# The last two batches of an attention and expert kernel: order of the sums, engine of the normalise, size of the stores

## Chip, core and metric

The kernel runs on one core of one Trainium2 chip. The metric is the device time of one execution in microseconds (us), the median of several runs.

## What is computed

The input is 16 batches of 512 tokens with 128 features, all float32. First comes single-head attention with a projection, a residual addition and a layer norm. Then every token goes two ways: to the one expert of eight that its gate prefers (a gelu network of 128, 512 and 128 features, with limited capacity), and through a shared residual network of the same shape. Both results are mixed by two coefficients, the residual is added, and a last layer norm follows. Cut to what matters here:

```python
h = jax.nn.gelu(jnp.einsum('ecm,emi->eci', dispatched, inter_w) + inter_b[:, None, :])
expert_out = jnp.einsum('eci,eim->ecm', h, output_w) + output_b[:, None, :]
moe_out = jnp.einsum('sec,ecm->sm', combine, expert_out)
rh = jax.nn.gelu(attn_out @ res_inter_w + res_inter_b)
res_mlp_out = rh @ res_output_w + res_output_b
coef = jax.nn.softmax(attn_out @ res_coef, axis=-1)
out = res_mlp_out * coef[:, :1] + moe_out * coef[:, 1:]
out = out + residual
x = _layernorm(x + out)        # (x - mean) / sqrt(var + 1e-5), per token
```

## The kernel before

The program has three stages, each written as one instruction stream per engine: attention with the gate, the experts, and the residual network with the final sum. The streams are unrolled, and the engines meet through semaphores only. The change touches the third stage (`residual`), which starts at about 335 us.

A batch there is 128 partitions times J = 4 token blocks of 128 features. NB is 16, so the last two batches are 14 and 15. For batch b:

- TensorE computes the residual network's first half (`res_up`, lines 157 to 159, four chunks), ScalarE the gelus (`res_gelu`, line 164), and TensorE the second half (`res_down`, line 178) into one PSUM bank of four blocks. For batch 15 the second half is done block by block into four banks (`last_down`, lines 187 and 189), each with a count of its own on the semaphore `last_done`.
- ScalarE scales the residual rows (`weigh`, line 1185) into `y0`. Batch b - 1 is weighed behind the second gelu of batch b, and batch 15 behind everything.
- VectorE adds the second half's result from PSUM, times a coefficient, to `y0`, giving `y1` (`first`, line 1233); then the experts' rows, which SyncE loads four batches ahead (`load_moe`, line 1296), times the other coefficient, to `y1`, giving `y2` (`second`, line 1241). Then come the row statistics (`end`, line 1267), four small operations for the moments (lines 44 to 50), the mean (line 1270) and the variance (line 1273). For batch 15 the order of the two sums is turned already: `last_first` (line 1250) adds the experts' rows, `last_second` (line 1258) the blocks from PSUM, and `end` comes behind all four blocks.
- GpSimd raises the variance to the power -1/2 (`factor`, line 1208) and normalises (`norm`, line 1215, four operations per batch).
- SyncE stores a batch in one transfer of 256 KB (line 1307), in order, and at the end waits for all stores (line 1310). Then every engine drains and meets the others at the closing barrier (line 1361).

VectorE's stream, written out by hand, is in its last steps: the two sums and the statistics of batch 13; the first sum of 14, the first of 15, the second of 14 with its statistics; the second of 15 with its statistics. `wait(...)` leaves a wait out where its count is not positive. `KEPT` and `EARLY` are batches done ahead in the earlier stages.

Of the kernel before, what the change touches and what calls it, by code (L numbers as in the profile page):

```python
# [9 lines left out]
ALU = mybir.AluOpType  # L10
# [8 lines left out]
def build(nc, x_tok, x_T, w_attn, b_proj, small, inter_w, output_w, res_w, res_out_w, res_out_b, consts, tokens,  # L19
# [4 lines left out]
    NB, T, D = x_tok.shape  # L24
    J = T // P
# [26 lines left out]
    with ExitStack() as ctx:  # L52
# [3 lines left out]
        def sem(name):  # L56
            return ctx.enter_context(nc.semaphore(name))
# [36 lines left out]
        coef_all = sb("coef_all", [P, NB, J, 4])  # L94

        psum = [ctx.enter_context(nc.psum_tensor(f"bank{i}", [P, 512], F32)) for i in range(8)]
# [28 lines left out]
        out2_done = sem("out2_done")  # L125
        last_done = sem("last_done")
# [3 lines left out]
        y1_ready = sem("y1_ready")  # L130

        def wait(eng, s, n):

            if not isinstance(n, int) or n > 0:
                eng.wait_ge(s, n)
# [998 lines left out]
        def residual():  # L1134
            st2 = sb("st2", [P, J, 6])
            mom2 = sb("mom2", [P, J, 3])
            mean2 = sb("mean2", [P, 2, J])
# [11 lines left out]
            rs2_ready = sem("rs2_ready")  # L1149
            res_ready = sem("res_ready")  # L1150
            stored = [sem(f"stored{i}") for i in range(2)]
            moe_v = moe_dram.rearrange("(b p j) d -> p b (j d)", p=P, j=J)
            out_v = out.rearrange("b (p j) d -> p b (j d)", j=J)

# [26 lines left out]
            def scalar(act):  # L1181
                def weigh(b, u):
                    wait(act, y1_ready, J * (b - 1))
                    for j in range(J):
                        act.activation(y0[:, u, j], rows[:, b, j, 0:D], ACT.Copy, scale=coef_all[:, b, j, 3:4])\
                            .then_inc(y0_ready, 1)

                def step(b, u, k):
                    for c in range(IC):
                        if late(b):  # L1190
                            res_gelu(act, b, u, c)
                        if c == 1:
                            weigh(b - 1, 1 - u)
                    if late(b + 2):
                        res_high(act, b + 2, u)

                act.wait_ge(s_ready, NB)
                for b in range(EARLY):
                    weigh(b, b % 2)
                res_high(act, EARLY + 2, EARLY % 2)  # L1200
                for b in range(EARLY + 1, NB + 1):
                    step(b, b % 2, b % 4)

            def gpsimd(po):
                def factor(b, u):
                    po.wait_ge(ve2_ready, b + 1)
                    wait(po, res_ready, J * (b - 1))
                    po.tensor_tensor(rs2[:, u], ve2[:, u], expo[:, 0:J], ALU.pow).then_inc(rs2_ready, 1)  # L1208

                def norm(b, u):  # L1210
                    po.wait_ge(mean2_ready, b + 1)
                    po.wait_ge(rs2_ready, b + 1)
                    wait(po, stored[u], (b // 2) * 16)
                    for j in range(J):
                        po.tensor_scalar(res[:, u, j], y2[:, u, j], mean2[:, u, j:j + 1], rs2[:, u, j:j + 1],  # L1215
                                         ALU.subtract, ALU.mult).then_inc(res_ready, 1)

                for b in range(NB):
                    factor(b, b % 2)
                    norm(b, b % 2)  # L1220

            def vector(ve):
                def first(b, k):
                    if b < KEPT:
                        r = r_early[:, b]
                        ve.wait_ge(r_kept, b + 1)
                    else:
                        r = psum[4 + k]
                        ve.wait_ge(out2_done, b + 1)
                    ve.wait_ge(y0_ready, J * (b + 1))  # L1230
                    wait(ve, y2_ready, J * (b - 3))
                    for j in range(J):
                        ve.scalar_tensor_tensor(y1[:, k, j], r[:, j * D:(j + 1) * D], coef_all[:, b, j, 0:1],
                                                y0[:, b % 2, j], ALU.mult, ALU.add).then_inc(y1_ready, 1)

                def second(b, u, k):
                    ve.wait_ge(moe_loaded[k], (b // 4 + 1) * 16)
                    wait(ve, res_ready, J * (b - 1))
                    for j in range(J):
                        ve.wait_ge(y1_ready, J * b + j + 1)  # L1240
                        ve.scalar_tensor_tensor(y2[:, u, j], moe[:, k, j], coef_all[:, b, j, 2:3], y1[:, k, j],
                                                ALU.mult, ALU.add).then_inc(y2_ready, 1)
                    end(b, u)

                def last_first(b, u, k):
                    ve.wait_ge(y0_ready, J * (b + 1))
                    ve.wait_ge(moe_loaded[k], (b // 4 + 1) * 16)
                    wait(ve, y2_ready, J * (b - 3))
                    for j in range(J):
                        ve.scalar_tensor_tensor(y1[:, k, j], moe[:, k, j], coef_all[:, b, j, 2:3], y0[:, u, j],  # L1250
                                                ALU.mult, ALU.add).then_inc(y1_ready, 1)

                def last_second(b, u, k):
                    wait(ve, res_ready, J * (b - 1))
                    for j in range(J):
                        ve.wait_ge(y1_ready, J * b + j + 1)
                        ve.wait_ge(last_done, j + 1)
                        ve.scalar_tensor_tensor(y2[:, u, j], psum[j][:, 0:D],
                                                coef_all[:, b, j, 0:1], y1[:, k, j],
                                                ALU.mult, ALU.add).then_inc(y2_ready, 1)  # L1260
                    end(b, u)

                def end(b, u):
                    wait(ve, mean2_ready, b)
                    for j in range(J):
                        ve.wait_ge(y2_ready, J * b + j + 1)
                        ve.bn_stats(st2[:, j], y2[:, u, j]).then_inc(st2_ready, 1)
                    ve.wait_ge(st2_ready, J * (b + 1))
                    moments(ve, st2, mom2, var2, mom2_step, MS * b)
                    ve.tensor_scalar(mean2[:, u], mom2[:, :, 0], 0.5, None, ALU.mult).then_inc(mean2_ready, 1)  # L1270
                    ve.wait_ge(mom2_step, MS * b + MS)
                    wait(ve, rs2_ready, b - 1)
                    ve.tensor_scalar(ve2[:, u], var2[:], LN_EPS, None, ALU.add).then_inc(ve2_ready, 1)

                def step(b, u, k):
                    if late(b + 1) and b > EARLY + 1:
                        res_low(ve, b + 1, 1 - u)
                    if b <= NB:
                        first(b - 2, (k - 2) % 4)
                    if b == NB:  # L1280
                        last_first(NB - 1, 1 - u, (k - 1) % 4)
                    for q in range(ended(b - 1), ended(b)):
                        if q < NB - 1:
                            second(q, q % 2, q % 4)
                        else:
                            last_second(q, q % 2, q % 4)

                for b in range(EARLY):
                    first(b, b)
                res_low(ve, EARLY + 2, EARLY % 2)  # L1290
                for b in range(EARLY + 2, NB + 2):
                    step(b, b % 2, b % 4)
            def sync(sp):
                def load_moe(b):
                    wait(sp, y2_ready, J * (b - 3))
                    sp.dma_start(moe[:, b % 4].rearrange("p j d -> p (j d)"), moe_v[:, b])\
                        .then_inc(moe_loaded[b % 4], 16)

                for k in range(2):
                    sp.wait_ge(e_stored[k], 16 * J * NT // 2)  # L1300
                for b in range(4):
                    load_moe(b)
                for b in range(NB):
                    if b + 4 < NB:
                        load_moe(b + 4)
                    sp.wait_ge(res_ready, J * (b + 1))
                    sp.dma_start(out_v[:, b:b + 1], res[:, b % 2].rearrange("p j d -> p (j d)"))\
                        .then_inc(stored[b % 2], 16)
                for k in range(2):
                    sp.wait_ge(stored[k], 16 * NB // 2)  # L1310

            return sync, tensor, scalar, vector, gpsimd

# [122 lines left out]
```

## Time and profile before

| | us |
|---|---|
| median of 3 runs (lowest, highest) | 437.84 (436.46, 438.17) |
| the profiled execution | 436.64 |
| its span, first to last instruction | 434.5 |
| TensorE busy in the span | 402.9 (93%) |
| VectorE busy | 324.6 (75%) |
| ScalarE busy | 302.0 (70%) |
| GpSimd busy | 289.3 (67%) |

The profile is of one execution, so its times are compared with its own 436.64; what lies around the span is 2.14 us. Busy shares are over the whole span and mix the three stages. In the rows below, PE is TensorE, DVE is VectorE, ACT is ScalarE, POOL is GpSimd and SP is SyncE; a q behind a name is the engine's instruction queue. "x4" is four instructions merged into one row, whose duration is from the first start to the last end. A bracket gives the idle time of the engine ahead of the row, and what ended it.

### The profile page before, as it was taken

The page shows a single profiled execution, that of the slowest core. Times are in us where ns is not written, and L with a number is a line of the kernel's source. Part 1 is how long each engine was busy: PE and PEld are TensorE (multiplying, and loading weights), DVE is VectorE, ACT ScalarE, POOL GpSimd, SP SyncE. Part 2 cuts the span into 40 slices and gives each one's busy share as a digit, 9 for nine tenths or more (in the row PEclk, how much of TensorE's full clock was granted, in tenths as well). Part 3 has the DMA queues.
Part 4 walks back from the last instruction along what each step waited for, and adds up shares of the span by engine and source line. Part 5 has one row for each costly group of instructions (what it writes and reads, how often), then busy time and mean ns, then how long its engine had stood idle before and what let it go on. Part 6 is the DMA issues. An engine that isn't in the chain of part 4 may idle for free. (4 is left out here: it accounts for less than half of the span.)

```text
span 434.5 us, 8178 instructions
## 1 busy us (share of the span) xinstructions
PE 402.9 (93%) x2365; PEld 321.8 (74%) x2365; DVE 324.6 (75%) x1141; ACT 302.0 (70%) x614; POOL 289.3 (67%) x300
## 2 busy tenths in 40 slices
PE   4699999999999999988999999999999999999950
PEld 3567767777777777765887888888877899999950
DVE  4655777778887777776418999999993688988760
ACT  2467777887777777777657788788776967657620
POOL 3415578887777777775550476666667479999864
PEclk9999999999999999999999999999999999999985
DMA  5645133444111111400023242333111232343201
GB/s 188 248 147 176 48 112 136 141 158 155 64 62 55 55 32 31 127 6 8 8 58 121 81 107 86 90 110 101 54 37 38 82 95 97 111 135 97 87 36 48
DMA packets 26514, 39.42 MB, mean 91 GB/s; under 512 B 4656, under 2 KB 9905, under 8 KB 26470
## 3 DMA queue, kind: packets, MB, share of 16 engines
q1 hardware_dynamic: 21412, 34.35, 24.3%
q0 software_dynamic: 4096, 4.08, 3.2%
q10 hardware_dynamic: 962, 0.47, 0.4%
q8 instruction: 19, 0.31, 0.3%
q14 instruction: 25, 0.20, 0.1%
HBM read 22.10 MB, written 21.23 MB: 100 GB/s over the span
## 5 line engine op out<-in xcount | busy, mean ns | idle before, releaser
L1068 POOL DMA_INDIRECT moe_dram<-e_out,s_in x64 | 66.8, 1044 | 52.4 <-ACT e_out L1017 36.3
L213 POOL DMA_INDIRECT slots_dram<-rows,slot_all x64 | 63.3, 989 | 39.4 <-DVE slot_all L658 24.8
L178 PEld LDWEIGHTS bank<-res_out,h 128*128 128x128 f32 x480 | 62.1, 191 | 5.0 <-ACT h L164 0.3
L178 PE MATMUL bank<-res_out,h 128*128 128x128 f32 x480 | 62.8, 275 | 0.1
L164 ACT ACTIVATE h<-bank,vecs 128x512 f32<-128x512 f32 x64 | 43.1, 684 | 27.8 <-PE bank L159 27.8
L375 PE MATMUL bank<-probT,x_in 128*128 128x512 f32 x128 | 57.8, 593 | 0.8 <-issue 0.8
L512 ACT ACTIVATE prob<-bank,nmax 128x512 f32<-128x512 f32 x64 | 43.9, 688 | 18.1 <-DVE nmax L619 18.1
L1215 POOL TENSOR_SCALAR res<-y,mean,rs 128x128 f32<-128x128 f32 x64 | 54.3, 860 | 2.7 <-issue 2.3
L1006 ACT ACTIVATE h<-bank,vecs 128x512 f32<-128x512 f32 x64 | 43.9, 689 | 14.5 <-PE bank L957 8.3
L619 DVE TENSOR_REDUCE nmax<-bank 128x1 f32<-128x512 f32 x64 | 43.8, 690 | 6.5 <-PE bank L366 6.5
L1109 DVE TENSOR_TENSOR hL<-h,hH 128x512 fp32r<-128x512 f32 x64 | 45.9, 717 | 2.2
L375 PEld LDWEIGHTS bank<-probT,x_in 128*128 128x128 f32 x128 | 24.0, 189 | 24.7 <-issue 23.5
L538 ACT ACTIVATE probT<-bank 128x512 f32<-128x512 f32 x64 | 34.6, 595 | 10.8 <-PE bank L416 10.2
L416 PE MATMUL bank<-cst,prob 128*128 128x128 f32 x256 | 33.8, 275 | 2.1 <-ACT probT L538 2.1
L843 POOL TENSOR_TENSOR xtL<-xt_in,xtH 128x512 fp32r<-128x512 f32 x16 | 20.3, 1270 | 19.5 <-ACT xtH L499 19.5
L157 PE MATMUL bank<-xH,resH 128*128 128x512 f32 x64 | 30.0, 468 | 1.7 <-DVE xL L150 1.7
L416 PEld LDWEIGHTS bank<-cst,prob 128*128 128x128 f32 x256 | 29.4, 146 | 2.8 <-issue 2.6
L364 PE MATMUL bank<-xtH,zH 128*128 128x512 f32 x64 | 27.5, 430 | 1.8 <-DVE zL L613 1.8
L1107 DVE CAST hH<-h 128x512 fp32r<-128x512 f32 x64 | 29.1, 455 | 0.0
L955 PE MATMUL bank<-sH,wiH 128*128 128x512 f32 x64 | 27.6, 431 | 0.5 <-DVE sL L1102 0.5
L518 ACT ACTIVATE rows<-r,nb,rs 128x128 f32<-128x128 f32 x64 | 26.2, 479 | 1.2 <-DVE nb L626 1.2
L860 POOL TENSOR_TENSOR rs<-vq,expo 128x8 f32<-128x8 f32 x16 | 26.2, 1640 | 0.0
(158 smaller groups left out, 1017.6 us busy)
## 6 DMA issues: line engine op xcount, KB each, us to landing
slots_dram<-empty_t SPq DMA_DIRECT2D x4, 1056.0 KB, 6.6
s_in<-slots_dram SPq DMA_DIRECT2D x16, 264.0 KB, 2.7
xt_in<-x_T SPq DMA_DIRECT2D x16, 256.0 KB, 2.8
x_in<-x_tok SPq DMA_DIRECT2D x16, 256.0 KB, 2.6
moe_dram<-zero_t SPq DMA_DIRECT2D x4, 1024.0 KB
moe<-moe_dram SPq DMA_DIRECT2D x16, 256.0 KB, 2.9
out<-res SPq DMA_DIRECT2D x16, 256.0 KB, 2.0
wi_in<-inter_w SPq DMA_DIRECT2D x8, 256.0 KB, 3.1
```

The lines of the kernel that those rows point to most:

```text
L164: act.activation(h2[:, u, c], psum[c][:], ACT.Gelu_apprx_tanh, bias=res_bias[:, c:c + 1])\
L178: mm = pe.matmul(R, h2[:, u, c, j * P:(j + 1) * P], res_out[:, c], start=False, stop=(c == IC - 1), skip_group_check=True)
L213: po.indirect_dma_start(out=slots_dram, out_offset=bass.IndirectOffsetOnAxis(ap=slot_all[:, b, j:j + 1], axis=0), in_=rows[:, b, j], in_of ...
L375: mm = pe.matmul(psum[6][:], x_in[:, u, k], probT[:, u, k], start=(k == 0), stop=(k == J - 1))
L416: mm = pe.transpose(psum[4 + j % 2][:, k * P:(k + 1) * P], prob[:, j, k * P:(k + 1) * P], ident)
L512: act.activation(prob[:, j], psum[j][:], ACT.Exp, bias=nmax[:, u, j:j + 1], accum_out=rsum[:, u, j:j + 1]).then_inc(prob_ready, 1)
L538: act.activation(probT[:, u, :, j * P:(j + 1) * P], psum[4 + j % 2][:].rearrange("p (k q) -> p k q", k=J), ACT.Copy)\
L619: ve.tensor_reduce(nmax[:, u, j:j + 1], psum[j][:], AX.X, ALU.max, negate=True)\
L1006: act.activation(h[:, c], psum[c][:], ACT.Gelu_apprx_tanh, bias=e_bcol[:, e, c:c + 1]).then_inc(h_ready, 1)
L1068: po.indirect_dma_start(out=moe_dram, out_offset=bass.IndirectOffsetOnAxis(ap=s_in[:, t % RING, j, D:D + 1].bitcast(U32), axis=0), in_=e_o ...
L1109: ve.tensor_tensor(hL[:, u, c], h[:, c], hH[:, u, c].bitcast(F32), ALU.subtract)\
L1215: po.tensor_scalar(res[:, u, j], y2[:, u, j], mean2[:, u, j:j + 1], rs2[:, u, j:j + 1], ALU.subtract, ALU.mult).then_inc(res_ready, 1)
```

## The change

- ScalarE weighs batch 14 behind the first gelu of batch 15, and batch 15 behind the second; nothing is left for its last step.
- VectorE adds the experts' rows of batches 14 and 15 first (`moe_first`), then batch 14's bank from PSUM (`bank_second`, the four blocks followed by the statistics). For batch 15 (`last_second`) each block's sum is followed by that block's statistics.
- VectorE normalises batches 14 and 15 (`norm`, now in its stream, at its very end, batch 14 and then 15). GpSimd keeps both powers and normalises batches 0 to 13.
- SyncE stores batches 14 and 15 in two halves of two blocks each (128 KB), each behind a wait for its two normalise operations on new semaphores (`ending`).

```diff
--- before.py
+++ after.py
@@ -1149,6 +1149,7 @@
             rs2_ready = sem("rs2_ready")
             res_ready = sem("res_ready")
             stored = [sem(f"stored{i}") for i in range(2)]
+            ending = [sem(f"ending{i}") for i in range(2)]
             moe_v = moe_dram.rearrange("(b p j) d -> p b (j d)", p=P, j=J)
             out_v = out.rearrange("b (p j) d -> p b (j d)", j=J)
 
@@ -1189,8 +1190,11 @@
                     for c in range(IC):
                         if late(b):
                             res_gelu(act, b, u, c)
-                        if c == 1:
-                            weigh(b - 1, 1 - u)
+                        if b < NB - 1:
+                            if c == 1:
+                                weigh(b - 1, 1 - u)
+                        elif b == NB - 1 and c < 2:
+                            weigh(b - 1 + c, (b - 1 + c) % 2)
                     if late(b + 2):
                         res_high(act, b + 2, u)
 
@@ -1217,7 +1221,8 @@
 
                 for b in range(NB):
                     factor(b, b % 2)
-                    norm(b, b % 2)
+                    if b < NB - 2:
+                        norm(b, b % 2)
 
             def vector(ve):
                 def first(b, k):
@@ -1242,7 +1247,7 @@
                                                 ALU.mult, ALU.add).then_inc(y2_ready, 1)
                     end(b, u)
 
-                def last_first(b, u, k):
+                def moe_first(b, u, k):
                     ve.wait_ge(y0_ready, J * (b + 1))
                     ve.wait_ge(moe_loaded[k], (b // 4 + 1) * 16)
                     wait(ve, y2_ready, J * (b - 3))
@@ -1250,21 +1255,44 @@
                         ve.scalar_tensor_tensor(y1[:, k, j], moe[:, k, j], coef_all[:, b, j, 2:3], y0[:, u, j],
                                                 ALU.mult, ALU.add).then_inc(y1_ready, 1)
 
-                def last_second(b, u, k):
+                def bank_second(b, u, k):
+                    ve.wait_ge(out2_done, b + 1)
                     wait(ve, res_ready, J * (b - 1))
                     for j in range(J):
                         ve.wait_ge(y1_ready, J * b + j + 1)
-                        ve.wait_ge(last_done, j + 1)
-                        ve.scalar_tensor_tensor(y2[:, u, j], psum[j][:, 0:D],
+                        ve.scalar_tensor_tensor(y2[:, u, j], psum[4 + k][:, j * D:(j + 1) * D],
                                                 coef_all[:, b, j, 0:1], y1[:, k, j],
                                                 ALU.mult, ALU.add).then_inc(y2_ready, 1)
                     end(b, u)
 
+                def last_second(b, u, k):
+                    wait(ve, res_ready, J * (b - 1))
+                    wait(ve, mean2_ready, b)
+                    for j in range(J):
+                        ve.wait_ge(y1_ready, J * b + j + 1)
+                        ve.wait_ge(last_done, j + 1)
+                        ve.scalar_tensor_tensor(y2[:, u, j], psum[j][:, 0:D], coef_all[:, b, j, 0:1], y1[:, k, j],
+                                                ALU.mult, ALU.add).then_inc(y2_ready, 1)
+                        ve.wait_ge(y2_ready, J * b + j + 1)
+                        ve.bn_stats(st2[:, j], y2[:, u, j]).then_inc(st2_ready, 1)
+                    spread_of(b, u)
+
+                def norm(b, u, waits):
+                    ve.wait_ge(mean2_ready, b + 1)
+                    ve.wait_ge(rs2_ready, b + 1)
+                    wait(ve, stored[u], (b // 2) * 16)
+                    for j in range(J):
+                        ve.tensor_scalar(res[:, u, j], y2[:, u, j], mean2[:, u, j:j + 1], rs2[:, u, j:j + 1],
+                                         ALU.subtract, ALU.mult).then_inc(waits, 1)
+
                 def end(b, u):
                     wait(ve, mean2_ready, b)
                     for j in range(J):
                         ve.wait_ge(y2_ready, J * b + j + 1)
                         ve.bn_stats(st2[:, j], y2[:, u, j]).then_inc(st2_ready, 1)
+                    spread_of(b, u)
+
+                def spread_of(b, u):
                     ve.wait_ge(st2_ready, J * (b + 1))
                     moments(ve, st2, mom2, var2, mom2_step, MS * b)
                     ve.tensor_scalar(mean2[:, u], mom2[:, :, 0], 0.5, None, ALU.mult).then_inc(mean2_ready, 1)
@@ -1275,13 +1303,15 @@
                 def step(b, u, k):
                     if late(b + 1) and b > EARLY + 1:
                         res_low(ve, b + 1, 1 - u)
-                    if b <= NB:
+                    if b < NB:
                         first(b - 2, (k - 2) % 4)
-                    if b == NB:
-                        last_first(NB - 1, 1 - u, (k - 1) % 4)
                     for q in range(ended(b - 1), ended(b)):
-                        if q < NB - 1:
+                        if q < NB - 2:
                             second(q, q % 2, q % 4)
+                        elif q < NB - 1:
+                            moe_first(q, q % 2, q % 4)
+                            moe_first(q + 1, (q + 1) % 2, (q + 1) % 4)
+                            bank_second(q, q % 2, q % 4)
                         else:
                             last_second(q, q % 2, q % 4)
 
@@ -1290,6 +1320,8 @@
                 res_low(ve, EARLY + 2, EARLY % 2)
                 for b in range(EARLY + 2, NB + 2):
                     step(b, b % 2, b % 4)
+                norm(NB - 2, (NB - 2) % 2, ending[0])
+                norm(NB - 1, (NB - 1) % 2, ending[1])
             def sync(sp):
                 def load_moe(b):
                     wait(sp, y2_ready, J * (b - 3))
@@ -1303,11 +1335,18 @@
                 for b in range(NB):
                     if b + 4 < NB:
                         load_moe(b + 4)
-                    sp.wait_ge(res_ready, J * (b + 1))
-                    sp.dma_start(out_v[:, b:b + 1], res[:, b % 2].rearrange("p j d -> p (j d)"))\
-                        .then_inc(stored[b % 2], 16)
+                    if b < NB - 2:
+                        sp.wait_ge(res_ready, J * (b + 1))
+                        sp.dma_start(out_v[:, b:b + 1], res[:, b % 2].rearrange("p j d -> p (j d)"))\
+                            .then_inc(stored[b % 2], 16)
+                    else:
+                        for n in range(2):
+                            sp.wait_ge(ending[b % 2], 2 * (n + 1))
+                            sp.dma_start(out_v[:, b, 2 * n * D:2 * (n + 1) * D],
+                                         res[:, b % 2, 2 * n:2 * (n + 1)].rearrange("p j d -> p (j d)"))\
+                                .then_inc(stored[b % 2], 16)
                 for k in range(2):
-                    sp.wait_ge(stored[k], 16 * NB // 2)
+                    sp.wait_ge(stored[k], 16 * (NB // 2 + 1))
 
             return sync, tensor, scalar, vector, gpsimd
```

## Rows read from the trace of the kernel before

**Rows 1.** Chain that ended last, in order of time; columns: start us, us, what.

```profile
427.02 1.55 POOL res L1215 x2
```

**Rows 2.** Instructions at the closing barrier, line 1361: engine, op, ns min/median/max, start us.

```profile
L1361 DVEq DRAIN  x1: 207/207/207, 422.4 to 422.4; - x1
...
L1361 POOLq DRAIN  x1: 8697/8697/8697, 425.5 to 425.5; - x1
...
L1361 SPq DRAIN  x1: 7/7/7, 430.9 to 430.9; - x1
...
L1361 POOLq EVENT_SEMAPHORE  x2: 17/17/17, 434.3 to 434.3; - x2
```

**Rows 3.** Timeline, GpSimd at the end: start us, us, engine line operation, idle before.

```profile
421.15 3.14 POOL L1215 TENSOR_SCALAR res<-y,mean,rs 128x128 f32<-128x128 f32 x4 [0.17 <-issue]
...
424.26 1.03 POOL L1208 TENSOR_TENSOR rs<-ve,expo 128x4 f32<-128x4 f32 x1
...
425.45 3.12 POOL L1215 TENSOR_SCALAR res<-y,mean,rs 128x128 f32<-128x128 f32 x4 [0.17 <-issue]
```

**Rows 4.** Timeline, VectorE from batch 13's first sum to the last variance.

```profile
408.31 1.13 DVE L1233 SCALAR_TENSOR_TENSOR y<-bank,coef_all,y 128x128 f32<-128x128 f32 x4 [1.59 <-PE bank L178]
...
414.90 1.13 DVE L1233 SCALAR_TENSOR_TENSOR y<-bank,coef_all,y 128x128 f32<-128x128 f32 x4 [2.73 <-PE bank L178]
...
415.94 1.22 DVE L1250 SCALAR_TENSOR_TENSOR y<-moe,coef_all,y 128x128 f32<-128x128 f32 x4
...
417.08 1.13 DVE L1241 SCALAR_TENSOR_TENSOR y<-moe,coef_all,y 128x128 f32<-128x128 f32 x4
...
419.03 0.17 DVE L44 TENSOR_REDUCE mom<-st 128x8 f32<-128x16 f32 x1
...
419.70 0.17 DVE L1273 TENSOR_SCALAR ve<-var 128x4 f32<-128x4 f32 x1
...
419.82 1.13 DVE L1258 SCALAR_TENSOR_TENSOR y<-bank,coef_all,y 128x128 f32<-128x128 f32 x4
...
420.86 0.86 DVE L1267 BATCH_NORM_STATS2 st<-y 128x6 f32<-128x128 f32 x4
...
422.43 0.17 DVE L1273 TENSOR_SCALAR ve<-var 128x4 f32<-128x4 f32 x1
```

**Rows 5.** Timeline, ScalarE around the second gelu of batch 15.

```profile
410.83 0.69 ACT L164 ACTIVATE h<-bank,vecs 128x512 f32<-128x512 f32 x1 [1.14 <-PE bank L159]
...
411.41 1.27 ACT L1185 ACTIVATE y<-rows,coef_all 128x128 f32<-128x128 f32 x4
```

**Rows 6.** SyncE's last expert-row load (timeline), and landing of all 16 (by line).

```profile
402.03 0.43 SPq L1296 DMA_DIRECT2D moe<-moe_dram  x1
...
DMA to landing us min/median/max: 2.5/2.9/3.6
```

**Rows 7.** Timeline, TensorE's last block.

```profile
417.93 1.11 PE L189 MATMUL bank<-res_out,h 128*128 128x128 f32 x8
```

**Rows 8.** Timeline, two powers on GpSimd and what VectorE did beside them.

```profile
349.33 0.69 DVE L150 TENSOR_TENSOR xL<-kept_T,xH 128x512 fp32r<-128x512 f32 x1
...
349.51 1.42 POOL L1208 TENSOR_TENSOR rs<-ve,expo 128x4 f32<-128x4 f32 x1 [6.64 <-DVE ve L1273]
...
392.54 1.02 POOL L1208 TENSOR_TENSOR rs<-ve,expo 128x4 f32<-128x4 f32 x1
...
392.86 1.12 DVE L1241 SCALAR_TENSOR_TENSOR y<-moe,coef_all,y 128x128 f32<-128x128 f32 x4
```

**Rows 9.** Line 774 on VectorE: duration ns min/median/max, start, shapes.

```profile
L774 DVE TENSOR_SCALAR bias_lo<-bias_lo,cst x1: 274/274/274, 13.6 to 13.6; 2x128 f32<-2x128 f32 x1
```

**Rows 10.** SyncE: loads, last store (timeline); landing of the 16 stores (by line).

```profile
344.06 1.75 SPq L1296 DMA_DIRECT2D moe<-moe_dram  x4
...
428.60 0.33 SPq L1307 DMA_DIRECT2D out<-res  x1
...
DMA to landing us min/median/max: 2.0/2.0/3.1
```

## The prediction

> **What bounds the kernel now.** I read the chain that ended last first [rows 1]: it ends with GpSimd's normalise operations and holds nothing of TensorE, so what sets the end is a serial tail of GpSimd, not the engine with the most work. The second view is what each engine does at the closing barrier of the program [rows 2]. The reader is to see there that four engines are nearly through: VectorE's drain ends at 422.6, SyncE's at 430.9. GpSimd's drain begins at 425.5, takes 8.70, and ends at 434.2; the barrier follows at 434.3 and the span ends at 434.5. SyncE, whose last store has landed, stands there for 3.4 us. So the last store does not end the program. GpSimd's last instruction does, which ends at 425.45 + 3.12 = 428.57 [rows 3]; 5.63 us of drain follow it and 0.3 us of barrier, together 5.93.
>
> Third, how GpSimd comes to 428.57. The power of batch 14 ends before 421.15, its normalise runs 421.15 to 424.29, and only then come the power of batch 15 (1.03) and its normalise (3.12) [rows 3]. But VectorE had handed over batch 15's variance at 422.43 + 0.17 = 422.60 [rows 4]. GpSimd is the later of the two.
>
> Fourth, VectorE between 412 and 422.6 [rows 4]. It idles 2.73 until 414.90, when TensorE completes the bank of batch 14; then come three groups of four row operations one after the other (about 1.05 from start to start), the statistics of 14, and batch 15's addition and statistics, which start at 419.82 only because everything before stands in line.
>
> **The change part by part.** *ScalarE.* Weighing 14 moves from behind the second gelu of batch 15 to ahead of it, weighing 15 into the place of 14's. Each is four activations, 1.27 together [rows 5]. The second gelu begins at 410.83 after 1.14 of idleness, so the group ahead of it runs in that gap, from about 409.6 to 410.85: at most 0.03 late. The weighing of 15 then stands exactly where 14's stood. The waits that ScalarE now meets earlier are for VectorE's sums of batches 12 and 13; the later of them is written at 408.31 + 1.13 = 409.44 [rows 4], before 411.4. Cost nothing, covered by ScalarE's waiting for TensorE; were the cover gone, 1.27 would fall on the gelus.
>
> *VectorE ahead of 414.90.* The sums with the experts' rows, for 14 and 15, replace the sum at 414.90: 1.13 and 1.22 [rows 4], in the gap of 2.73 that begins at 412.17. They end near 414.4. Their inputs are there: weights of 15 at 412.68, and batch 15's expert rows, whose load went out at 402.03 and takes 3.6 at worst to land [rows 6]. Cost nothing, but 0.5 of cover remains.
>
> *VectorE from 414.90.* Now the bank's sum is the second sum, and the statistics follow at once. Before, from the start of that second sum to the variance it took 419.70 + 0.17 - 417.08 = 2.79 [rows 4]. So the variance of 14 is there at 417.69, against 419.87: two groups came out of the way, 2.18.
>
> *Batch 15 by blocks.* It starts at 417.64 (0.12 behind the start of the last step of 14, as at 419.70 and 419.82 [rows 4]). Each block's statistics now wait for the sum just ahead. One sum lasts 0.341 (the four last 1.13 at a spacing of 0.263), one statistics operation 0.275, spaced 0.195 (four last 0.86) [rows 4]. A dependent pair is spaced by the full duration and about 0.04, so a block is 0.38 + 0.195 = 0.575, four reach 2.38 with the last one's end, and the moments to the variance add 0.04 + 0.84 (419.03 to 419.87): 3.26, against 422.60 - 419.82 = 2.78 in one line. Upper bound, if nothing overlaps within a block: 3.64. I take 3.26, since independent instructions overlap in every group of these rows. TensorE is not in the way: its last block ends at 419.04 [rows 7], and the fourth sum would start at 417.64 + 3 x 0.575 = 419.37. Only 0.3 of cover there. The variance of 15 is ready at 420.90, against 422.60.
>
> *GpSimd.* It keeps the powers and loses eight normalise operations of 0.78. The power of 14 runs at 417.8 and is out of the way; that of 15 starts at 420.98. It takes 1.03, and 1.42 in one case, at 349.51, where it began while VectorE subtracted one SBUF tensor from another [rows 8]. Here VectorE's first normalise of 14 starts at 420.85, so I take 1.23, half way, and keep 1.03 and 1.42. GpSimd's last instruction thus ends at 422.21, against 428.57: 6.36 earlier.
>
> *The normalise on VectorE.* No row shows this form at full height; the nearest are the tensor-by-column operation on 2x128 (0.274) [rows 9] and the sum with a column (0.341, spacing 0.263). Four cost 0.87 to 1.13. Batch 15's wait for the power: start 422.3, end 423.2 to 423.45. Behind the wait on VectorE nothing is queued; SyncE's last two stores wait for it.
>
> *Half stores.* Four in place of two. SyncE issues one in 0.33 [rows 10]; the last goes out at 423.2 to 423.45 and lands 2.0 later (3.1 at worst), SyncE is through 0.3 behind that: 425.5 to 426.9. GpSimd's drain, if it keeps its 5.63, ends at 427.84. So the normalise's price and the halves both lie under 1 to 2 us of cover: they cost and bring nothing, and what brings something is that GpSimd has less to do.
>
> *Sum.* 422.21 + 5.93 = 428.14 for the span, 6.36 less than 434.5. The profiled execution took 436.64, so 430.28. It lies 1.2 below the median of the runs, 437.84, and near the lowest, 436.46; from the median the same gain gives 431.48. I say 430.9, between them. With the bounds (2.78 to 3.64 for batch 15 and 1.03 to 1.42 for the power) the gain is 5.8 to 7.0, that is 429.6 (7.0 off 436.64) to 432.0 (5.8 off 437.84): the likeliest case's own range.
>
> *A rule beside this sum.* The row at 349.51 has the power 0.39 longer than usual; against it, the power at 392.54 took 1.02 although four sums with two SBUF inputs ran beside it, undisturbed at 1.12 [rows 8]. The Trainium skill, SBUF — State Buffer, section "Who interferes with whom", says that a VectorE tensor-by-scalar operation in a two-port mode, or one with two SBUF inputs, and a GpSimd operation share a port pair, and that the later one is blocked until the first is done. By that rule the 392.54 row should show a stretch, which it does not; by it the power of 15 could stand behind batch 14's normalise, the rival below, near 430.8 in place of 430.28.
>
> **The rivals.** *The power is held behind VectorE's normalise.* If all four operations of batch 14 pass first, the power starts at 420.85 + 0.87 = 421.72 and ends at 422.75: 0.54 later than I took, 430.8 and 432.0 from the two starts. For it speaks 349.51, against it 392.54 [rows 8].
>
> *The drain belongs to the normalise on GpSimd.* If the 5.63 come from those eight operations and are short after a power, the end goes over to the stores: 425.5 + 0.3 = 425.8, 8.7 less: 427.9 and 429.1. For it: VectorE's drain ends with its last instruction [rows 2], so a drain need not take long. Against: nothing was running on GpSimd in those 5.63 us.
>
> *The drain counts from where it is issued.* Its 8.70 began at 425.5, just behind the first of the last four operations [rows 2, 3]. Issued behind the power at 421.03, it would end at 429.73, span 430.03, gain 4.47: 432.2 and 433.4. Against it: VectorE's and SyncE's end when the engine is through.
>
> *The half stores go one after another,* each starting when the one before has landed. From the first, at 421.4, four of 3.1 end at 433.8, and the gain is gone; at the 3.6 of the slowest load they end at 435.8, span 436.4, 1.9 longer: 438.5 and 439.7, slower. It decides from 3.1 a store. Against it: four loads of twice the size were issued within 1.75 us, and none took more than 3.6 to land [rows 6, 10], which a queue of that sort can't do.
>
> **How the numbers follow.** Sum as it stands 0.58; power held 0.13; drain short 0.14; drain from issue 0.10; stores in series 0.02; something that eats it without my seeing where, 0.03. A run-to-run spread of 0.4% makes 0.5% (2.2 us) about what can be told from no change. All but the last two cases are faster by more than that: 0.95; the last ones share 0.03 and 0.02. The range goes from 428.5, into the case of the short drain, to 433.3, nearly through the case of the drain from its issue.
>
> **What the changed profile would show.** Right: VectorE without its gap before 414.9, its first sum from the bank still near 414.9, the variance of 15 near 420.9, a last GpSimd instruction near 422.2, and a drain there that still ends about 5.6 us behind it, later than SyncE's. Wrong: a drain that ends with the power (then the stores end the span, and the halves matter); a drain of 8.7 again; a power over 1.5; VectorE waiting for TensorE within batch 15; or a gelu after 410.83 that starts later than before, which would delay TensorE's last blocks.

## The result, and the profile after

The changed kernel takes 431.09 us (median of 5 runs, 429.88 to 431.75) against 437.95 for the kernel before in the same comparison: a ratio of 0.984, 95% interval 0.982 to 0.987. That is 6.9 us less at the medians; 430.9 and a gain of 6.36 were predicted. The profiled execution took 431.64, with a span of 429.8.

Rows of the closing barrier of the changed kernel (engine, operation, ns min/median/max, start us), which answer to [rows 2]:

```profile
L1400 POOLq EVENT_SEMAPHORE  x2: 17/17/17, 429.6 to 429.7; - x2
...
L1400 POOLq DRAIN  x1: 6755/6755/6755, 422.8 to 422.8; - x1
L1400 DVEq DRAIN  x1: 1026/1026/1026, 424.2 to 424.2; - x1
...
L1400 SPq DRAIN  x1: 7/7/7, 427.1 to 427.1; - x1
```

GpSimd's drain is still the last to end, at 422.8 + 6.76 = 429.6, and SyncE has been through since 427.1. The timeline of the changed kernel's GpSimd shows what it drained behind, and answers to [rows 3]:

```profile
419.57 1.03 POOL L1212 TENSOR_TENSOR rs<-ve,expo 128x4 f32<-128x4 f32 x1 [0.62 <-DVE ve L1301]
422.87 1.07 POOL L1212 TENSOR_TENSOR rs<-ve,expo 128x4 f32<-128x4 f32 x1 [2.28 <-DVE ve L1301]
```

The last instruction is now a power, ending at 423.94. The drain ends 5.65 us behind it; before it was the same (5.63 by the rounded rows). The length is the same behind a power as behind a normalise.

VectorE's timeline in the changed kernel, answering to [rows 4]:

```profile
413.92 2.19 DVE L1255 SCALAR_TENSOR_TENSOR y<-moe,coef_all,y 128x128 f32<-128x128 f32 x8
416.70 1.13 DVE L1263 SCALAR_TENSOR_TENSOR y<-bank,coef_all,y 128x128 f32<-128x128 f32 x4 [0.59 <-PE bank L178]
...
419.31 0.17 DVE L1301 TENSOR_SCALAR ve<-var 128x4 f32<-128x4 f32 x1
419.50 0.35 DVE L1274 SCALAR_TENSOR_TENSOR y<-bank,coef_all,y 128x128 f32<-128x128 f32 x1
419.88 0.29 DVE L1277 BATCH_NORM_STATS2 st<-y 128x6 f32<-128x128 f32 x1
420.10 0.33 DVE L1274 SCALAR_TENSOR_TENSOR y<-bank,coef_all,y 128x128 f32<-128x128 f32 x1
...
422.62 0.17 DVE L1301 TENSOR_SCALAR ve<-var 128x4 f32<-128x4 f32 x1
422.74 1.11 DVE L1285 TENSOR_SCALAR res<-y,mean,rs 128x128 f32<-128x128 f32 x4
424.04 1.11 DVE L1285 TENSOR_SCALAR res<-y,mean,rs 128x128 f32<-128x128 f32 x4 [0.19 <-issue]
```

The gap ahead of the bank of batch 14 has shrunk from 2.73 to 0.59. But the bank itself comes at 416.70 here, against 414.90, and that isn't the change's doing. TensorE's granted clock by stretch (the last three numbers of a line are the clock, the DMA share and GB/s) differs ahead of the third stage, where the two programs do the same work. First the changed kernel, then the kernel before:

```profile
200.00:210.00 10.00, 7.97 (x47) 6.41 (x47) 5.40 (x29) 6.32 (x11) 5.63 (x7) 0.89 0.03 6
210.00:220.00 10.00, 9.83 (x76) 8.65 (x76) 4.57 (x26) 7.58 (x12) 4.33 (x5) 0.94 0.03 9
```

```profile
200.00:210.00 10.00, 7.97 (x54) 6.43 (x52) 5.40 (x29) 6.58 (x12) 5.62 (x7) 1.00 0.03 7
210.00:220.00 10.00, 9.84 (x81) 8.86 (x80) 4.57 (x26) 8.12 (x13) 5.61 (x7) 1.00 0.04 9
```

In this execution part of 200 to 220 ran at the lower of the two clock levels, 1.2 in place of 2.4 GHz: a matmul of the same form takes 0.63 in place of 0.39. First the changed kernel, then the kernel before:

```profile
208.94 0.63 PE L157 MATMUL bank<-xH,resH 128*128 128x512 f32 x1
```

```profile
208.35 0.39 PE L157 MATMUL bank<-xH,resH 128*128 128x512 f32 x1
```

Just ahead of it TensorE had waited 1.69 us for VectorE, until 206.90; but so it had in the kernel before, until 206.84, where the clock stayed up. The stage that follows comes 1.7 to 1.8 us later. The other profiled executions below go the same way, whatever the kernel: where 200 to 220 kept the full clock the bank of 14 comes at 414.6 to 414.9, where part of it ran at the lower one at 416.2 to 416.7, and at 418.2 in the one (the drain between the stages) whose clock also fell between 20 and 60. So what a change in the tail did is best read from the start of the bank's sum of batch 14 to the end of the span: 434.5 - 414.90 = 19.6 before, 429.8 - 416.70 = 13.1 after, a gain of 6.5. Spans are printed to 0.1 us, so differences of this kind are good to about 0.1.

### The profile page after: what moved, and what is told of

Read it like the earlier page. It is cut to its first block and busy times, and to the rows that moved or that the text cites. A ratio compares the mean times of both kernels' runs of the same rounds, so it can differ in the third digit from the quotient of the medians.

```text
span 429.8 us, 8180 instructions
## 1 busy us (share of the span) xinstructions
PE 405.2 (94%) x2365; PEld 323.6 (75%) x2365; DVE 325.2 (76%) x1149; ACT 302.0 (70%) x614; POOL 284.5 (66%) x292
## 3 DMA queue, kind: packets, MB, share of 16 engines
q0 software_dynamic: 4096, 4.08, 3.2%
## 5 line engine op out<-in xcount | busy, mean ns | idle before, releaser
L1068 POOL DMA_INDIRECT moe_dram<-e_out,s_in x64 | 67.8, 1059 | 51.6 <-ACT e_out L1017 34.9
L1006 ACT ACTIVATE h<-bank,vecs 128x512 f32<-128x512 f32 x64 | 43.9, 689 | 14.6 <-PE bank L957 10.4
L1219 POOL TENSOR_SCALAR res<-y,mean,rs 128x128 f32<-128x128 f32 x56 | 48.4, 876 | 2.4 <-issue 2.0
L538 ACT ACTIVATE probT<-bank 128x512 f32<-128x512 f32 x64 | 34.6, 595 | 10.8 <-PE bank L416 10.8
L843 POOL TENSOR_TENSOR xtL<-xt_in,xtH 128x512 fp32r<-128x512 f32 x16 | 20.3, 1270 | 19.6 <-ACT xtH L499 19.6
L533 ACT ACTIVATE kept_T<-bank,vecs 128x512 f32<-128x512 f32 x16 | 12.4, 778 | 19.9 <-PE bank L408 19.9
```

The costliest lines, as they stand in the source:

```text
L538: act.activation(probT[:, u, :, j * P:(j + 1) * P], psum[4 + j % 2][:].rearrange("p (k q) -> p k q", k=J), ACT.Copy)\
L1006: act.activation(h[:, c], psum[c][:], ACT.Gelu_apprx_tanh, bias=e_bcol[:, e, c:c + 1]).then_inc(h_ready, 1)
L1068: po.indirect_dma_start(out=moe_dram, out_offset=bass.IndirectOffsetOnAxis(ap=s_in[:, t % RING, j, D:D + 1].bitcast(U32), axis=0), in_=e_o ...
```

## The experiments

The edits are shown abridged, in the names of the program.

**One part each.** Two kernels hold one half of the change. The first is the kernel before with VectorE normalising batches 14 and 15, whole stores:

```diff
 gpsimd:  factor(b, b % 2)
-         norm(b, b % 2)
+         if b < NB - 2: norm(b, b % 2)
 vector:  ... last step
+         norm(NB - 2, 0, ending[0]); norm(NB - 1, 1, ending[1])
```

> The kernel before with one part of the change alone: VectorE normalises batches 14 and 15, at the end of its stream; order of the sums and whole stores as before. Theory: from the bank of batch 14 to the variance of batch 15 as before 7.7 us, then the power 1.15, the drain 5.65 and 0.2 of barrier: 14.7 against 19.6, so 4.9 less than before, about 433.0. Rival (the order of the sums brings the gain): within 1 us of before, about 437.

Measured: 432.86, ratio 0.988 (0.985 to 0.991); from the bank to the end 430.9 - 416.15 = 14.75. The second has the new order of the sums, the blocks and the early weighing, and leaves the normalise with GpSimd:

```diff
 vector:  moe_first(14); moe_first(15); bank_second(14); last_second(15) by blocks
-         norm(NB - 2, ...); norm(NB - 1, ...)
 gpsimd:  factor(b, b % 2)
-         if b < NB - 2: norm(b, b % 2)
+         norm(b, b % 2)
 sync:    whole stores behind res_ready
```

> The kernel before with the other part alone: experts' rows first, batch 15 by blocks, ScalarE's weighing ahead; GpSimd normalises all batches, whole stores. Theory: GpSimd's own row of power, four normalises, power, four normalises starts 2.2 us earlier, with the variance of batch 14, and is as long as before: 2.2 less, about 435.7. Rival (the variance of batch 15 sets the end): 1.7 less at most, and GpSimd idle ahead of the power of 15; or, if VectorE is the bound, as much as the whole change, 431.

Measured: 435.73, ratio 0.995 (0.993 to 0.997); from the bank to the end 433.5 - 416.17 = 17.3, 2.3 less than before. GpSimd's timeline in it:

```profile
419.03 1.03 POOL L1211 TENSOR_TENSOR rs<-ve,expo 128x4 f32<-128x4 f32 x1 [0.62 <-DVE ve L1291]
420.23 3.12 POOL L1218 TENSOR_SCALAR res<-y,mean,rs 128x128 f32<-128x128 f32 x4 [0.17 <-issue]
423.31 1.03 POOL L1211 TENSOR_TENSOR rs<-ve,expo 128x4 f32<-128x4 f32 x1
424.51 3.12 POOL L1218 TENSOR_SCALAR res<-y,mean,rs 128x128 f32<-128x128 f32 x4 [0.17 <-issue]
```

The row has no gap from its first power on, as before; only its start moved. Alone the parts bring 4.9 and 2.3, together 6.5: once GpSimd no longer normalises, it waits for the variance of batch 15 and not for its own queue, and the order is then worth what it brings that variance, 1.6.

**Are the half stores and the normalise's price covered?**

```diff
-for n in range(2): wait_ge(ending[b % 2], 2 * (n + 1)); two blocks, dma_start(...)
+wait_ge(ending[b % 2], J); dma_start(the whole batch)
```

> The changed kernel with whole stores of 256 KB for batches 14 and 15. Theory (GpSimd's drain, 5.6 us behind its last instruction, ends the program): SyncE is through some 0.3 us later than the changed kernel's 427.1, still 2 us ahead of GpSimd's drain; the same time as the changed kernel, about 431.1, 0.984 of before. Rival (the last store ends it): 0.3 to 0.6 us slower than the changed kernel, and GpSimd's drain ends with SyncE.

Measured: 431.46, ratio 0.987 (0.983 to 0.990), overlapping the changed kernel's interval. The 0.4 between the medians would suit the rival as well; the trace decides. From the bank to the end it is 429.6 - 416.43 = 13.2, within 0.1 of the 13.1 with halves, and GpSimd's drain ends 2.1 behind SyncE, which was through at 427.2, 10.8 behind the bank against 10.4 with halves. The 0.4 us that halves bring SyncE lie under GpSimd's drain.

**Is it GpSimd's last instruction that counts?** One kernel takes both late powers off GpSimd, so that it ends with batch 13's normalise:

```diff
 gpsimd:  for b in range(NB - 2): factor(b, b % 2); norm(b, b % 2)
 scalar:  ... end of stream
+         for b in (14, 15): wait_ge(ve2_ready, b + 1); activation(sd2, ve2, Sqrt)
 vector:  norm:
+         reciprocal(rs2[:, u], sd2[:, u])
```

> The changed kernel with the powers of batches 14 and 15 taken off GpSimd: ScalarE takes the square root, VectorE the reciprocal, ahead of its normalise. GpSimd ends with batch 13's normalise. Theory: its drain ends about 5.65 us behind that, some 5 us earlier than in the changed kernel, and the stores now end the program: SyncE through near 427.3 in the changed kernel's time, span 427.5, so 2.3 less than the changed kernel, about 428.8. Rival (the drain comes at a fixed time behind something else, such as the last store): no less than the changed kernel, 431.1.

Measured: 428.61, ratio 0.979 (0.976 to 0.982). The barrier in it:

```profile
L1407 POOLq DRAIN  x1: 9187/9187/9187, 413.3 to 413.3; - x1
...
L1407 SPq DRAIN  x1: 7/7/7, 425.2 to 425.2; - x1
```

GpSimd's last normalise ended at 413.22 + 3.62 = 416.84; the drain ends at 422.5, 5.65 later. Now SyncE is the last one, and the span ends 0.2 behind it, at 425.4: 10.8 from the bank (414.59), 2.3 less than the changed kernel. The opposite test gives GpSimd a later and trivial last instruction:

```diff
 gpsimd:  ... end of stream
+         wait_ge(ending[1], J); memset(late_t, 0.0)
```

> The changed kernel with one more GpSimd instruction: a memset of one column, behind a wait for VectorE's last normalise. Theory (the drain costs the same behind any last instruction): the memset runs near 1.3 us behind the power's end, and the drain ends 5.65 us behind the memset; the span is 1.3 to 1.4 us longer than the changed kernel's, measured from the bank of batch 14. Rival (the drain's length belongs to the kind of the last instruction, power or normalise): a drain that ends within 0.3 us of the memset, and the stores end the program, about 2.4 us shorter.

```profile
424.79 0.10 POOL L1228 MEMSET late_t<- 128x1 f32 x1 [1.27 <-DVE res L1288]
```

```profile
L1403 POOLq DRAIN  x1: 5745/5745/5745, 424.8 to 424.8; - x1
...
L1403 SPq DRAIN  x1: 7/7/7, 426.7 to 426.7; - x1
```

A memset of 0.10 us is followed by the same drain (5.63), and the span is 430.7 - 416.28 = 14.4 from the bank, 1.3 longer than the changed kernel's (432.56 in its one run). So neither the kind of the last instruction nor the issue of the drain sets its length: 8.70, 6.76, 9.19 and 5.75 from its start are all 5.63 to 5.65 from the end of the last work.

**What the 5.65 us are.** A program that writes only zeros closes seven blocks, each with a drain:

> Not the reference's computation: it writes zeros and closes seven short blocks, each with its own drain on every engine: GpSimd does in turn four memsets, one power of 128x4, one tensor-by-two-columns of 128x128, one indirect transfer whose landing it waits for, one power, one memset, and nothing. If the long drain belongs to the kind of instruction: 5 us behind power or normalise from the second block on. If it belongs to indirect transfers having run: short in the first three blocks and 5 us in every block from the fourth on. If to neither: short everywhere.

All its drains on GpSimd end within 0.15 us of the last work or landing, behind power, tensor-by-column, memset and one indirect transfer alike. So it is neither the kind of work nor one transfer. The next programs vary the number of indirect transfers, whose landing GpSimd waits for ahead of a memset and the drain:

> Not the reference's computation: it writes zeros, and seven blocks each close with a drain: four memsets; 16 indirect transfers, their landing and a memset; a memset; 32 transfers and a memset; a memset; 64 and a memset; a memset. If drains work off the indirect transfers at about 5.65 / 128 = 44 ns each: about 0.7, 1.4 and 2.8 us behind the memsets of the second, fourth and sixth block, and under 0.2 in the third, fifth and seventh. If the cost isn't by transfers: short or equal everywhere.

```profile
L50 POOLq DRAIN  x1: 1517/1517/1517, 36.7 to 36.7; - x1
...
L59 POOLq DRAIN  x1: 173/173/173, 38.5 to 38.5; - x1
...
L63 POOLq DRAIN  x1: 2812/2812/2812, 81.5 to 81.5; - x1
...
L76 POOLq DRAIN  x1: 5424/5424/5424, 168.5 to 168.5; - x1
```

> Not the reference's computation: as the drain count before, with 48, 96 and 128 indirect transfers in the second, fourth and sixth block. The last count gave 1.5, 2.8 and 5.4 us for 16, 32 and 64, about 0.2 + 0.08 a transfer, but the kernel of the study, with 128, has 5.65. If the cost grows with every transfer: 4.1, 8.0 and 10.6. If it stops growing near 64: 4.1, and 5.4 to 5.7 for both others.

```profile
L50 POOLq DRAIN  x1: 4130/4130/4130, 77.6 to 77.6; - x1
...
L63 POOLq DRAIN  x1: 8037/8037/8037, 206.6 to 206.6; - x1
...
L76 POOLq DRAIN  x1: 1422/1422/1422, 383.3 to 383.3; - x1
```

That is 4.13 for 48 and 8.04 for 96, but 1.42 for 128. From 16 to 96 transfers the drain costs 0.08 us for each, although all had landed, and the next drain behind it is short (0.17). (Every transfer here moves 128 rows, so a price by the row would look the same.) The shape was right and the price expected first, 44 ns, half of what it is. Neither form of the last expectation holds for 128. The trace shows where the rest went. Within that block the transfers follow each other after 0.30 or 0.31 us; ahead of the 114th GpSimd stood for 3.14:

```profile
363.08 0.97 POOL L80 DMA_INDIRECT scratch<-row,tok  x1 [3.14 <-issue]
```

From there on 15 transfers were issued, and 15 at 0.08 with 0.2 are 1.4, what the drain took. So by the price all that came before had been worked off by then, in that pause as it seems. The kernels of the study have such a pause too, shorter and again ahead of the 114th transfer since the last drain; this is the changed kernel:

```profile
323.57 1.11 POOL L1068 DMA_INDIRECT moe_dram<-e_out,s_in  x1 [1.06 <-issue]
```

In the kernel of the study, the first 64 transfers are those of the attention stage and the last 64 those of the experts. A drain between the stages tells them apart:

```diff
 gpsimd, end of the attention stage:  po.wait_ge(s_ready, NB)
+                                     po.drain()
```

> The changed kernel with a drain on GpSimd between the attention stage and the expert stage, behind the first 64 indirect transfers, where GpSimd waits 19 us. The drain at the end costs 5.65 for 128 transfers, which is the price of about 64. If it is the last 64, those of the experts, that are still to be worked off at the end: the drain between takes about 5.5, the one at the end stays at 5.65, and the time is that of the changed kernel. If the end's 5.65 are half the price for each of 128: 2.8 in both, and 2.4 us gained since the stores then end the program.

```profile
L900 POOLq DRAIN  x1: 5293/5293/5293, 227.1 to 227.1; - x1
```

```profile
L1401 POOLq DRAIN  x1: 6416/6416/6416, 424.3 to 424.3; - x1
```

The drain between took 5.29, from 227.1. The one at the end ends 5.3 us behind the last power (424.33 + 1.07 = 425.40; 424.3 + 6.42 = 430.7), so the price at the end is nearly that of the last 64 transfers alone: the first of the two forms, with 0.35 less at the end than it said. The first 64 took 170 us to issue, against some 80 for the 64 of the program with zeros, and cost as much to drain, so the price goes by the count and not by the time. With this drain the pause is gone: the 114th transfer follows after 0.30. That fits a first 64 that are for the most part worked off in the pause when no drain stands between, but the pause there is 0.76 longer than a usual gap, against 2.84 in the program with zeros, and by the price (an estimate from 5.65 against 5.3 for 64) some 68 transfers were left for the end and not 15. Why fewer are worked off there stays open. The kernel ran once (432.78).

**Moving the price.** Behind the last transfer of the experts GpSimd waits more than 6 us for VectorE anyhow (6.77 in the changed kernel). A drain there:

```diff
 gpsimd, end of the expert stage:  schedule(po, step)
+                                  po.drain()
```

> The changed kernel with one more instruction: a drain on GpSimd behind its last indirect transfer of the expert stage, where GpSimd then waits 6.6 us for VectorE. Theory (the 5.65 us are worked off once, for the 128 indirect transfers that GpSimd issued, at its next drain): the 5.65 go there, hidden, the drain at the end takes under 0.3 behind the last power, SyncE's stores end the program, span 2.3 to 2.5 less than the changed kernel, about 428.7. Rival (a drain at the end of a long program costs 5.65 whatever came before): no gain, 431.1, and the early drain short.

> The kernel before with that early drain alone. Theory: GpSimd's last normalise ends where it did, the drain behind it is short, the last store (issued at 428.6, SyncE through at 430.9) ends the program 0.3 later: span 431.2, 3.3 less, about 434.6. Rival: no gain, 437.9.

Measured: 428.86 in the changed kernel, ratio 0.979 (0.976 to 0.982); 434.69 in the kernel before, ratio 0.992 (0.989 to 0.995). The rows of the changed kernel with the early drain, line 1082 the new one:

```profile
L1082 POOLq DRAIN  x1: 10503/10503/10503, 339.4 to 339.4; - x1
```

```profile
L1401 POOLq DRAIN  x1: 1177/1177/1177, 422.4 to 422.4; - x1
...
L1401 SPq DRAIN  x1: 7/7/7, 426.8 to 426.8; - x1
```

The early drain ends at 349.9, and GpSimd's first power of the third stage starts at 351.00, still behind VectorE. At the end the drain is through with the power, at 423.6, and SyncE's stores end the program: 10.7 from the bank. One more kernel builds on this: GpSimd gets batch 14's normalise back, beside VectorE's work on batch 15, and only batch 15's power goes by square root and reciprocal.

```diff
 gpsimd:  for b in range(NB - 1): factor(b, b % 2); norm(b, b % 2)
 scalar:  wait_ge(ve2_ready, NB); activation(sd2, ve2[:, 1], Sqrt)
 vector:  norm(NB - 1): reciprocal, then four normalises
```

> The changed kernel with the early drain; GpSimd normalises batch 14 again (beside VectorE's batch 15), and batch 15's power is ScalarE's square root and VectorE's reciprocal. Theory: VectorE reaches the normalise of 15 about 0.6 us sooner, since the power of 1.07 becomes some 0.6 and nothing of batch 14 lies between; the last half store goes out 0.6 to 0.7 earlier than in the changed kernel, and the span is about 3.1 less than the changed kernel's: 428.0. Rival (drain at the end stays 5.65): GpSimd's normalise of 14 ends as its last power did before, so the time of the changed kernel, 431.1.

Measured: 427.60, ratio 0.977 (0.975 to 0.980), the lowest of all, but its interval overlaps those of the changed kernel with the early drain and of the kernel without late powers, and its tail from the bank is 425.8 - 414.89 = 10.9, no shorter than theirs. The expected 0.6 did not come. VectorE's last moments in it show one reason:

```profile
420.41 0.17 DVE L48 SCALAR_TENSOR_TENSOR var<-mom 128x4 f32<-128x4 f32 x1
420.61 0.35 DVE L50 SCALAR_TENSOR_TENSOR var<-mom,var 128x4 f32<-128x4 f32 x1
...
421.00 0.33 DVE L1308 TENSOR_SCALAR ve<-var 128x4 f32<-128x4 f32 x1
421.67 0.18 DVE L1288 RECIPROCAL rs<-sd 128x4 f32<-128x4 f32 x1 [0.34 <-ACT sd L1212]
421.88 1.16 DVE L1292 TENSOR_SCALAR res<-y,mean,rs 128x128 f32<-128x128 f32 x4
```

Two small operations take 0.35 and 0.33 in place of 0.16 and 0.17 (lines 50 and 1301 of the changed kernel) while GpSimd normalises (418.95 to 422.08), which is 0.35 of the 0.6. Running beside it is not enough for that, though. In the kernel before the same two ran beside a normalise of GpSimd (421.15 to 424.29 [rows 3]) at their usual length:

```profile
422.23 0.16 DVE L50 SCALAR_TENSOR_TENSOR var<-mom,var 128x4 f32<-128x4 f32 x1
...
422.43 0.17 DVE L1273 TENSOR_SCALAR ve<-var 128x4 f32<-128x4 f32 x1
```

What decides it is not shown. The normalise of 15 ends 423.04 - 414.89 = 8.15 behind the bank, 0.3 sooner than in the changed kernel (425.15 - 416.70 = 8.45). The last halves then go out behind a whole store issued at 422.10 and land in 2.2 (1.8 in the changed kernel), which takes what is left; that the whole store ahead is the reason is likely, not shown.

## Why the prediction was right

*What ends the program.* Right, and shown from both sides: by the memset that adds 1.3, by the powers taken away, and by the early drain, after which SyncE's stores are last. The rival of the drain that belongs to the normalise, and that of the drain counted from its issue, both fell: it is 5.65 behind any last work. But the prediction took this length over from the kernel before without a reason for it. The runs gave the reason: it is the price of indirect transfers, and the change leaves those as they were.

*ScalarE.* Right. The second gelu of 15 starts at 412.62, 4.08 us ahead of the bank of batch 14; before it was 4.07 (410.83 against 414.90). The rows of the changed kernel:

```profile
410.80 0.69 ACT L164 ACTIVATE h<-bank,vecs 128x512 f32<-128x512 f32 x1 [0.90 <-PE bank L159]
411.39 1.27 ACT L1186 ACTIVATE y<-rows,coef_all 128x128 f32<-128x128 f32 x4
412.62 0.69 ACT L164 ACTIVATE h<-bank,vecs 128x512 f32<-128x512 f32 x1
413.21 1.27 ACT L1186 ACTIVATE y<-rows,coef_all 128x128 f32<-128x128 f32 x4
```

*VectorE.* Bank to variance of 14: 419.48 - 416.70 = 2.78 (2.79 predicted). The blocks of 15 with their moments: 422.79 - 419.50 = 3.29 (3.26 predicted); a block is spaced 0.57 to 0.60. Within batch 15 TensorE was never waited for.

*The power.* 1.07, where 1.23 was taken between 1.03 and 1.42. VectorE's first four normalises ran beside it at 1.11, no longer than the next four, which ran alone. The rival that has the power held behind them is refuted; it would have ended 0.5 us later. The Trainium skill's rule on the shared port pair (SBUF — State Buffer, "Who interferes with whom") speaks of a tensor-by-scalar operation in a two-port mode. Whether this normalise ran in such a mode no run shows, so the pair does not decide on the rule.

*The normalise on VectorE.* Four in 1.11, within 0.87 to 1.13; one is 0.341, the upper of the two nearest rows. SyncE was through 2.5 us ahead of GpSimd's drain (1 to 2 predicted), so neither this price nor the size of the stores reached the end. The rival of stores in series fell with four half stores landing in 1.8 at the median.

*The sum.* 6.5 by the traces, 6.36 predicted. The power was 0.16 shorter than taken, and VectorE's way from the bank to the variance of 15 was 0.09 longer (422.79 - 416.70 = 6.09, against 6.00); the rest is rounding. That 431.09 lies within 0.2 of 430.9 is in part luck: 430.9 was half way between two starting points, and the runs of the changed kernel alone lie 1.9 apart. The two profiled spans lie only 4.7 apart (434.5 - 429.8), because the one after has the 1.8 us of lower clock ahead of its tail.

## What to carry to other kernels

When one engine's drain at the closing barrier ends long after the others', the instruction to move is that engine's last one, however small; the stores, which look like the end of the program, may have microseconds to spare. Then ask what the drain is working off: here a drain put where GpSimd was idle anyhow is worth 2.4 us from the bank to the end in the changed kernel and 3.4 in the kernel before (432.4 - 416.24 = 16.2), half of what the whole reordering brought. And compare tails from a common event, since an execution's clock ahead of them can move the whole tail by nearly 2 us.

## What the runs showed of the hardware

GpSimd's drain took 0.08 us for every indirect transfer that GpSimd had issued since its last drain (1.5, 2.8, 4.1, 5.4 and 8.0 us for 16, 32, 48, 64 and 96), in the kernels of the study some 80 us after the last of them, and it started on this behind the last instruction. In every trace with more than 113 transfers since a drain, GpSimd pauses ahead of the 114th (3.14 us in the program with 128 in one block, 1.05 or 1.06 in the kernels of the study, in place of 0.30), and less of the list is left behind it than was issued: the drain took 1.42 for 128 in one block, and in the kernel of the study the first 64 of 128 added only 0.35. How many transfers the pause works off, these runs don't settle.
